# The selective scan of a four-layer kernel: which engine makes the inputs, the products with C and the sums

## The diff under test

TensorE makes the inputs of all 16 states, each block of 128 steps as four matmuls between 64 by 64 tiles ("quarters"), with diagonals of 64 columns; the blocks are now strided (every eighth step). GpSimd makes all products with C and no inputs. VectorE only scans. TensorE adds the products in 32 by 32 tiles, 16 matmuls of 256 columns for each unit. All decays go to SBUF, in 5 buffers; hidden states have 8. dtx has one SBUF buffer, is turned in the free halves of the y banks between two groups, and is loaded for the next group at the head of a group's turn in the DMA queue. The bf16 parts of B and C are no longer made and stored by the first stage.

```diff
-                        for i in range(3):
-                            sp.dma_start(bc_d[d, k, 32 * i:32 * i + 32, h * TT:(h + 1) * TT],
-                                         part[DR * d:DR * d + 32, c % 2, i, :]).then_inc(s[f"st_bc{c % 2}"], 16)
...
-BY_TENSOR = tuple(range(1, NST, 2))
-BY_GPSIMD = tuple(range(0, NST, 2))
-VECTOR_STATES = (2, 3, 6, 10, 12, 14)
-POOL_STATES = tuple(n for n in range(NST) if n not in VECTOR_STATES)
-HALF = 64
+QUARTERS = 4
+HALF, QUARTER = 64, 32
 BLOCKS = CK // 128
-Y_EACH = 4 * 16
-C_EACH = 2 * 3 * 16
-
-
-def selective_scan(nc, sem, dt_d, dtx_d, xs_d, bc_d, row_d, y_d, kept, inputs_stored, y_stored, ahead):
+Y_EACH = QUARTERS * 16
...
+        NS, ND, NH = 2, 5, 8
         CHUNKS = SEQ * NC
         GROUPS = CHUNKS * EB
         UNITS = GROUPS * NST
         CARRIES = EB * NST
 
-
-
-        TURN_X, TURN_B = 12, 6
-        TURN_B_IN = EB - 2
-        Y_AT = 4
+        NR = NST + 6
+
+
+        LAG, Y_AT, TURNED_AT = 4, 4, 5
+        AHEAD = ND - 1
+
+        PART = CK // QUARTERS
...
+        def build_step(c, n):
+
+            return n - 4 if c == 0 else (c - 1) * CARRIES + 22 + 5 * n // 2
+
+        builds = {build_step(c, n): (c, n) for c in range(CHUNKS) for n in range(NST)}
...
+        halves = [(0, 0), (1, 1), (0, 1), (1, 0)]
+        quarters = [(i, (i + k) % QUARTERS) for k in range(QUARTERS) for i in range(QUARTERS)]
...
+        def steps_of(b, i=None):
+
+
+            first, last = (0, CK) if i is None else (i * TT, (i + 1) * TT)
+            return slice(first + b, last, BLOCKS)
+
+        def turned(b):
+
+            return p_y[:, b // 2, b % 2 * 128:b % 2 * 128 + 128]
+
+        def turned_rows():
+            return p_y[:, 0, PART:PART + BLOCKS * NST]
...
                 c, e = g // EB, g % EB
+                if g + 1 < GROUPS:
+                    hold(sp, s["sp_go"], s["x_turn"], g + 1)
+                    sp.dma_start(dtx, part(dtx_d, g + 1)).then_inc(s["dtx"], 16)
                 if g:
...
                 if e == EB - 1 and c + 1 < CHUNKS:
                     for n in range(NST):
-                        u = g * NST + n
-                        if not by_tensor(u):
-                            hold(sp, s["sp_go"], s["input_pool"], gpsimd_turn[u] + 1)
-                            load_b_row(c + 1, n)
-                        if by_pool(u):
-                            hold(sp, s["sp_go"], s["product_pool"], pool_turn[u] + 1)
-                            load_c_row(c + 1, n)
+                        hold(sp, s["sp_go"], s["product"], g * NST + n + 1)
+                        load_c_row(c + 1, n)
                 if g + 2 < GROUPS:
-                    hold(sp, s["sp_go"], s["input_pool"], (g + 1) * NP_S)
-                    hold(sp, s["sp_go"], s["x_turn"], g + 1)
-                    sp.dma_start(dtx[:, g % 2, :], part(dtx_d, g + 2)).then_inc(s[f"dtx{g % 2}"], 16)
                     hold(sp, s["sp_go"], s["decay"], (g + 1) * NST)
                     sp.dma_start(dt[:, g % 2, :], part(dt_d, g + 2)).then_inc(s[f"dt{g % 2}"], 16)
...
-            def make_input(u):
+            for u in range(UNITS):
                 g, n = u // NST, u % NST
-                if n == BY_GPSIMD[0]:
-                    pool.wait_ge(s[f"dtx{g % 2}"], (g // 2 + 1) * 16)
-                i = BY_GPSIMD.index(n)
                 if g % EB == 0:
-                    pool.wait_ge(b_loaded[i], (chunk_of(u) + 1) * 16)
-                turn = gpsimd_turn[u]
-                if turn >= NI:
-                    pool.wait_ge(s["scan"], u - 2 * NI + 1)
-                pool.tensor_tensor(inp[:, turn % NI, :], dtx[:, g % 2, :], b_row[:, i, :], ALU.mult
-                                   ).then_inc(s["input_pool"], 1)
-
-            def product(u):
-                g, n = u // NST, u % NST
-                i = POOL_STATES.index(n)
-                if g % EB == 0:
-                    pool.wait_ge(c_loaded[i], (chunk_of(u) + 1) * 16)
+                    pool.wait_ge(c_loaded[n], (chunk_of(u) + 1) * 16)
                 pool.wait_ge(s["carried"], u + 1)
                 h = hid[:, u % NH, :]
-                pool.tensor_tensor(h, h, c_row[:, i, :], ALU.mult).then_inc(s["product_pool"], 1)
-
-            for u in range(-4, UNITS + 1):
-                if u + 4 < UNITS and not by_tensor(u + 4):
-                    make_input(u + 4)
-                if u >= 1 and by_pool(u - 1):
-                    product(u - 1)
+                pool.tensor_tensor(h, h, c_row[:, n, :], ALU.mult).then_inc(s["product"], 1)
...
-                    ins = act.activation(diag_b[:, k, block_of(b)], ident[:, :], ACT.Copy, scale=b_t[:, b, n:n + 1])
+                    ins = act.activation(diag_b[:, i % NR, b, :], two_ident[:, :], ACT.Copy, scale=b_t[:, b, n:n + 1])
...
-                if by_tensor(u):
-                    wait(act, "scan", u - 2 * ND + 1)
-                    out = decay[:, tensor_turn[u] % ND, :]
-                else:
-                    wait(act, "scan", u - NS + 1)
-                    out = p_op[:, u % NS, :]
-                act.activation(out, dt[:, g % 2, :], ACT.Exp, scale=a_neg[:, g % EB, n:n + 1]).then_inc(s["decay"], 1)
+                wait(act, "scan", u - ND + 1)
+                act.activation(decay[:, u % ND, :], dt[:, g % 2, :], ACT.Exp, scale=a_neg[:, g % EB, n:n + 1]
+                               ).then_inc(s["decay"], 1)
...
+            turned_x(0)
             turned_b(0)
-            turned_x(0)
-            for u in range(-3, UNITS + Y_AT + 1):
+            for u in range(-4, UNITS + Y_AT + 1):
                 g, n = u // NST, u % NST
-                for part_of in range(2):
+                for part_of in (1, 0):
                     if u - part_of in builds:
-                        c, k = builds[u - part_of]
-                        make_diagonals(c, k, part_of)
+                        make_diagonals(*builds[u - part_of], part_of)
                 if 0 <= u - 1 < UNITS:
                     keep_state(u - 1)
-                if 0 <= u + 1 < UNITS and not by_tensor(u + 1):
-                    make_decay(u + 1)
-                if 0 <= u + 2 < UNITS and by_tensor(u + 2):
-                    make_decay(u + 2)
+                if 0 <= u + AHEAD < UNITS:
+                    make_decay(u + AHEAD)
                 if n == Y_AT and g >= 1:
                     y_out(g - 1)
-                if n == TURN_X and 0 <= g < GROUPS - 1:
-                    turned_x(g + 1)
-                if n == TURN_B - 1 and 0 <= g < GROUPS - EB and g % EB == TURN_B_IN:
-                    turned_b(g // EB + 1)
+                if n == TURNED_AT and 0 <= g < GROUPS:
+                    if g + 1 < GROUPS:
+                        turned_x(g + 1)
+                    if turns_b(g):
+                        turned_b(g // EB + 1)
...
+            for u in range(UNITS):
                 dve.wait_ge(s["decay"], u + 1)
                 if u >= NH:
                     dve.wait_ge(s["summed"], u - NH + 1)
                 start = 0.0 if chunk_of(u) % NC == 0 else carry[:, u % CARRIES:u % CARRIES + 1]
-                if by_tensor(u):
-                    dve.wait_ge(s["input_pe"], tensor_turn[u] + 1)
-                    rate, add = decay[:, tensor_turn[u] % ND, :], p_op[:, u % NS, :]
-                else:
-                    dve.wait_ge(s["input_pool"], gpsimd_turn[u] + 1)
-                    rate, add = p_op[:, u % NS, :], inp[:, gpsimd_turn[u] % NI, :]
-                dve.tensor_tensor_scan(hid[:, u % NH, :], rate, add, start, ALU.mult, ALU.add).then_inc(s["scan"], 1)
-
-            def product(u):
-                dve.wait_ge(s["carried"], u + 1)
-                dve.wait_ge(s["spread"], vector_turn[u] + 1)
-                h = hid[:, u % NH, :]
-                dve.tensor_tensor(h, h, p_c[:, :], ALU.mult).then_inc(s["product_dve"], 1)
-
-            for u in range(UNITS + 1):
-                if u < UNITS:
-                    scan(u)
-                if u >= 1 and not by_pool(u - 1):
-                    product(u - 1)
+                dve.wait_ge(s["input"], u + 1)
+                dve.tensor_tensor_scan(hid[:, u % NH, :], decay[:, u % ND, :], p_in[:, u % NS, :], start, ALU.mult, ALU.add
+                                       ).then_inc(s["scan"], 1)
 
...
             def turn_x(g):
 
-                pe.wait_ge(s[f"dtx{g % 2}"], (g // 2 + 1) * 16)
+                pe.wait_ge(s["dtx"], (g + 1) * 16)
                 for b in range(BLOCKS):
-                    mm = pe.transpose(p_c[:, block_of(b)], dtx[:, g % 2, block_of(b)], ident[:, :])
+                    mm = pe.transpose(turned(b), dtx[:, steps_of(b)], ident[:, :])
                 mm.then_inc(s["x_turn"], 1)
 
             def make_input(u):
-                g, k = u // NST, BY_TENSOR.index(u % NST)
-                if k == 0:
+                g, n, c = u // NST, u % NST, chunk_of(u)
+                if n == 0:
                     pe.wait_ge(s["dtx_t"], g + 1)
                 if g % EB == 0:
```

(129 more changed lines are left out.)

96 lines of the change are left out of this document (29 added, 67 removed).

## What the kernel has to compute

```python
x_norm = layernorm over channels of x_flat            # (4, 4096, 192)
x_in = concatenate([x_norm, x_norm[:, ::-1]])         # both directions
xr, z = split(x_in @ W_in)                            # 384 inner channels
xr = silu(causal depthwise conv of 4 taps(xr) + conv_b)
dbl = xr @ W_xproj                                    # 12 for dt, 16 B, 16 C
dt = softplus(dbl[..., :12] @ W_dt + b_dt)
def step(h, inp):                                     # h: 384 channels x 16 states
    h = exp(dt_t[:, :, None] * A) * h + (dt_t * x_t)[:, :, None] * B_t[:, None, :]
    y_t = einsum('ben,bn->be', h, C_t)
y = (ys + xr * D) * silu(z); out2 = y @ W_out
out = (forward + reversed) * 0.5 + x_flat
# then: windows with squeeze-excite and 3x3 convs; attention over channels of 24 with a sigmoid gate;
# attention with 96 latent channels
```

## Baseline

| what | value |
|---|---|
| median of 3 executions | 2497.54 us (2494.06 to 2499.16) |
| the profiled execution's own time | 2508.26 us |
| its span, slowest core | 2506.4 us |
| spans of the 8 cores | 2477.7 to 2506.4 us |
| TensorE busy | 2056.0 us (82%) |
| TensorE weight loads busy | 1098.2 us (44%) |
| VectorE busy | 1779.8 us (71%) |
| ScalarE busy | 1157.0 us (46%) |
| GpSimd busy | 1154.4 us (46%) |

### Profiler output for the unedited kernel

How to read it: one execution, slowest core, us unless ns; L and a number is a source line. 1 busy time by engine, 2 the same in 40 slices (tenths; PEclk the granted TensorE clock), 3 DMA queues, 4 the chain that set the end, 5 groups by cost and what they waited for, 6 DMA issues and landing times. The chain is left out here.

```text
span 2506.4 us, 31177 instructions; the slowest of 8 cores (2477.7 to 2506.4 us)
## 1 busy us (share of the span) xinstructions
PE 2056.0 (82%) x11878; PEld 1098.2 (44%) x11878; DVE 1779.8 (71%) x1525; ACT 1157.0 (46%) x1874; POOL 1154.4 (46%) x572
## 2 busy tenths in 40 slices
PE   7986368788778888878775749849999999999998
PEld 3332134444444444545443214414333332567776
DVE  1898269999999999999997457761666662134443
ACT  3664356656575757574753020011144546044443
POOL 0242169999999999999996012222200000000000
PEclk9898679999999999999999867875899999589999
DMA  2367973627181617171712956610000000000000
GB/s 62 101 239 235 236 149 95 188 58 198 44 204 43 213 43 206 51 205 51 202 35 55 309 108 105 97 21 0 0 1 1 1 1 1 1 1 7 8 1 13
DMA packets 113763, 224.77 MB, mean 90 GB/s; under 512 B 43744, under 2 KB 48912, under 8 KB 113232
## 3 DMA queue, kind: packets, MB, share of 16 engines
q1 hardware_dynamic: 113616, 222.78, 33.8%
HBM read 151.73 MB, written 71.01 MB: 89 GB/s over the span
## 5 line engine op out<-in xcount | busy, mean ns | idle before, releaser
L714 POOL TENSOR_TENSOR b_hid<-b_hid,b_c_row 128x1024 f32<-128x1024 f32 x240 | 566.2, 2366 | 50.5 <-ACT b_carry L767 29.5
L860 PE MATMUL b_p_op<-b_diag_b,b_dtx_t 128*128 128x128 f32 x3072 | 396.9, 283 | 165.1 <-DVE b_hid L821 156.9
L860 PEld LDWEIGHTS b_p_op<-b_diag_b,b_dtx_t 128*128 128x128 f32 x3072 | 362.1, 194 | 329.3 <-DVE b_hid L821 184.4
L704 POOL TENSOR_TENSOR b_inp<-ahead_room,b_b_row 128x1024 f32<-128x1024 f32 x192 | 454.5, 2367 | 8.9 <-DMA b_b_row<-row_scratch 8.9
L899 PE MATMUL b_p_y<-b_hid,kept_ident 64*64 64x512 f32 x3072 | 373.2, 596 | 7.1 <-POOL b_hid L714 6.2
L821 DVE TENSOR_TENSOR_SCAN b_hid<-b_decay,b_carry,b_p_op 128x1024 f32<-128x1024 f32 x144 | 336.0, 2333 | 2.7 <-PE b_p_op L860 1.5
L821 DVE TENSOR_TENSOR_SCAN b_hid<-b_p_op,b_carry,b_inp 128x1024 f32<-128x1024 f32 x144 | 336.4, 2336 | 0.0
L767 ACT ACTIVATE b_carry<-b_hid 128x1 f32<-128x1 f32 x384 | 76.3, 199 | 336.1 <-DVE b_hid L821 332.4
L1615 DVE TENSOR_REDUCE g_part_max<-g_p_s 128x1 f32<-128x1024 f32 x128 | 155.4, 1221 | 98.2 <-PE g_p_s L1722 97.2
L763 ACT ACTIVATE b_decay<-ahead_room,ahead_a_neg 128x1024 f32<-128x1024 f32 x192 | 217.7, 1134 | 0.0
L763 ACT ACTIVATE b_p_op<-ahead_room,ahead_a_neg 128x1024 f32<-128x1024 f32 x192 | 211.6, 1102 | 0.1
(11 more groups left out here) (215 smaller groups left out, 2995.3 us busy)
## 6 DMA issues: line engine op xcount, KB each, us to landing
b_c_row<-row_scratch SPq DMA_DIRECT2D x80, 512.0 KB, 16.7
b_b_row<-row_scratch SPq DMA_DIRECT2D x64, 512.0 KB, 16.7
xs_scratch<-a_xs SPq DMA_DIRECT2D x16, 768.0 KB, 5.7
dt_scratch<-a_dt SPq DMA_DIRECT2D x16, 768.0 KB, 7.0
dtx_scratch<-a_dtx SPq DMA_DIRECT2D x16, 768.0 KB, 5.8
ahead_room<-dt_scratch SPq DMA_DIRECT2D x24, 512.0 KB, 3.6
ahead_room<-dtx_scratch SPq DMA_DIRECT2D x24, 512.0 KB, 3.6
ahead_room<-xs_scratch SPq DMA_DIRECT2D x24, 512.0 KB, 5.5
```

The costliest lines, as they stand in the source:

```text
L704: pool.tensor_tensor(inp[:, turn % NI, :], dtx[:, g % 2, :], b_row[:, i, :], ALU.mult).then_inc(s["input_pool"], 1)
L714: pool.tensor_tensor(h, h, c_row[:, i, :], ALU.mult).then_inc(s["product_pool"], 1)
L860: mm = pe.matmul(p_op[:, u % NS, block_of(b)], dtx_t[:, g % 2, block_of(b)], diag_b[:, k, block_of(b)], start=True, stop=True)
```

## A guess before measuring

GpSimd was to replace VectorE as the bound: 1,035 - 907 - 30 + 5, about 103 us saved, 88 us after some 15 us of likely GpSimd waits. Forecast 2,410 us, between 2,372 and 2,520 us.

## Timing with the edit

Slower: a run takes 8.1% more time than it did.

The changed kernel takes 2699.4 us (median of 4, 2697.4 to 2702.6) against 2498.4 us before: ratio 1.0809, 95% interval 1.0789 to 1.0829. It is 201 us slower, where 88 us less was forecast. Ratios compare fast executions alone: in some executions, whatever the kernel, the cores of a die show a lower clock and take some per cent longer.

A forecast was written before the change was run, and what follows sets the result against it.

The forecast's parts named there:

- VectorE bounds the kernel before: In the scan before the change, VectorE was taken as the bound, busy 99.5 of 100 us, with GpSimd at 97.4.
- the change leaves it 2.33 us a state: In the scan, VectorE loses its products with C and keeps only scans, 2.33 us a state.
- 384 x 2.71 = 1,035 us: Length of the scan before the change: 384 states at one per 2.71 us, about 1,035 us.
- GpSimd becomes the bound, at 2.36 us a state: In the changed scan, GpSimd makes all 384 products and sets the pace: about 2.36 us a state, 907 us.
- TensorE needs about 1.8 us a state and is just hidden: In the changed scan, TensorE's 96 records a state cost at most 2.5 us, about 1.8 us if half the 26 ns is latency.
- an upper bound for a weight load (26 ns): TensorE's cost per record: eight weight loads of 64 by 64 tiles in 0.21 us, at most 26 ns each.
- The other side: If 32 by 32 tiles and loads don't run side by side, TensorE needs 2.9 us a state; kernel about 2,580 us.
- The 30 us for turns between groups: Unhidden waits in the scan: turns between groups, dtx's single buffer behind C's rows, TensorE one input ahead; 30 us added.
- The 5 us from the first stage: Fewer stores at the end of the first stage were to return about 5 us.

## Afterwards

### Why the prediction was wrong

The main cause of the 201 us: TensorE came to wait for its own instructions. The change cut the inputs and sums into many small matmuls, from about 37 to 192 instructions for a state (one of 16 states of 128 channels by 1,024 steps), and they come to the engine in blocks of 256 (one 16 KB packet each). From 330 to 1,500 us TensorE stood still at the same place of the 256 in 228 of 274 blocks, 389 us in all counted from the start of one instruction to the start of the next, and began a block every 3.88 us (median; 4.27 us in the mean), though running one takes about 2.5 us. With two input buffers VectorE has one input ahead, so a standstill reaches it, and GpSimd behind it, nearly whole: from 330 to 1,500 us TensorE was idle for 362 us (30 of them one wait for dtx), VectorE waited 376 us for its inputs, and a state took 3.3 us. That TensorE's instructions are the cause is shown by a pair of runs that share tiles, columns and products: with the sums in 64 by 64 tiles and 144 instructions a state the kernel took 2500.6 us, and with each of these matmuls cut in four, 192 a state, 2676.0 us, at granted clocks of 0.95 and 0.94 in the scan. Halving the columns that the sums stream, at 192 instructions, changed nothing (ratio 1.0809 to the kernel before, both times).

That blocks of 16 KB, 256 instructions, are fetched while the one before runs is what the Trainium skill states ("Runtime: NRT & Kernel Launch", Instruction fetch mechanics), and the trace agrees in the size. The page also has the cost as mostly hidden. Here that held before the change, with a block every 18 us, and did not hold after it, with a standstill of 1.39 us (median) in most blocks; the measurement decides.

Point by point:

- That VectorE bounds the kernel before and that the change leaves it 2.33 us a state was right: its scan stayed at 2.341 us, and it fell from 99.5 to 67 busy us of 100. The scan before was put at 384 x 2.71 = 1,035 us; the product is 1,041, and from first scan to last it measured 1,051 us. That is small beside what follows.
- That GpSimd becomes the bound, at 2.36 us a state, did not come. Its product did take 2.361 us, but in the changed kernel a product passed every 3.30 us. It became the bound in the one run that had fewer instructions (144), the rows of C loaded only once and the second group's dtx early: 2.44 us a state, GpSimd 95% busy, 2386.8 us. The forecast of 2,410 us lies nearer to that kernel than to the changed one.
- That TensorE needs about 1.8 us a state and is just hidden holds the step that failed. The work itself was sized well, 1.16 us for the input and 0.72 us for the sum at full clock, 1.9 us, though in part by luck: the figure came from an upper bound for a weight load (26 ns) times the number of records, 2.5 us, cut by a guess that half of it is latency. What failed is that this was taken for all there is. It prices the running of instructions; their arrival was put at nothing. 192/256 of 3.88 us is 2.9 us a state, and of the mean 4.27 us it is 3.2 us, both above GpSimd's 2.36 us.
- The other side, in which tiles don't run side by side, a record costs 30 ns and the kernel takes 2,580 us: the time went to that side and further, but by another way. The tiles did run side by side (32 matmul records of 256 columns in 0.72 us).
- The 30 us for turns between groups, TensorE only one input ahead, and a late dtx behind the rows of C: one wait of 30.3 us for dtx was there, but once, at the head of the scan, where the load stood behind the later stages' constants; moving it gave 24 us. That TensorE is only one input ahead is likely what lets its standstills through to VectorE, but no run had more input buffers. A price for C's traffic was missing: loading its rows only once gave 104 us, by late packets of instructions and a clock nearer 1.0, as the trace suggests.
- The 5 us from the first stage: the first scan began at 280.7 us instead of 307.7 us, 27 us sooner. What the scan lost is thus more than the kernel did: from first scan to last it took 1,288 us instead of 1,051.
- TensorE's clock was not in the sum. It fell to 0.91 in the scan, the engine being busy 433 of 600 us with its standstills between. It was 1.00 where the engine was busy 600 or 530 of 600 us, and 0.85 at 400. It adds to the loss, but isn't the main cause: from 330 us to the last scan, 328 scans began in 1,031 us of full clock, 3.14 us a state, against 2.68 us before, and 49 in 205 us of half clock, 4.19 us. An estimate from these: at 3.14 us the 49 would have taken 51 us less. No run set the clock alone.

### What to carry to other kernels

Splitting matmuls into small tiles saves columns and costs instructions, and these have a supply of their own: in this kernel TensorE got 256 per 3.5 to 3.9 us at best, some 14 to 15 ns each, with the columns of the sums halved as well as whole. Count an engine's instructions per step of the loop beside its busy time; if the count times 15 ns comes near the bound of the step, larger matmuls that stream more can be the faster ones. Here 144 a state, 2.2 us by that count against GpSimd's 2.36 us, still left standstills in a third of the blocks. In a profile, "issue" idle time that returns after equal numbers of instructions (weight loads and matmuls counted apart) is the sign, and a loop with one buffer ahead passes each standstill on.

### What the runs showed of the hardware

- The standstill is not tied to the work: it stood at the same place of every 256 instructions (weight load and matmul counted apart) in 228 of 274 blocks. By the packets' part of the trace a block began 1.2 to 1.6 us after its 16 KB packet had ended, and the packet itself took 1.0 us in the median and left about 1.2 us after the block before was begun.
- 64 by 64 tiles ran side by side, 64 records of 64 columns in 1.17 us. The same input in 64 by 128 row tiles took 2.00 us for 32 records of 64 columns, about as long as in one 128 by 128 tile (2.05 us for 16 records of 128 columns before the change). That different tiles load weights and multiply in parallel ("TensorEngine Tiling (Array Packing)" of the Trainium skill, Key Properties) held for 64 by 64 and 32 by 32 here and did not show for 64 by 128.
- With the columns of the sums halved TensorE's granted clock was 0.85 in the scan instead of 0.90, and the time stayed.
